# Laying the rows of x, of the experts' results and of the output 64 to a partition in DRAM, in a four-layer graph and mixture-of-experts kernel

## The edit

Three arrays in DRAM are numbered by partition first: row p * 64 + (2 * graph + tile) in place of row graph * 256 + tile * 128 + p. They are the input x, `rows_out` (within each choice) and the output. The 8 rows that a transfer moves for one partition are then 4 KB in one piece, where they were 8 pieces of 512 bytes. The host rearranges x before the launch and the output after it. The target row numbers of the scatter, which a GpSimd iota makes, follow the new order. The number of DMA instructions, the bytes of each and all arithmetic on the engines stay.

```diff
@@ route
                 for k in range(CHOICES):
-                    made(pool.iota(target[:, :, :, k * TILES:(k + 1) * TILES], [[NODES, GRAPHS], [P, TILES]], base=k * TOKENS, channel_multiplier=1))
+                    made(pool.iota(target[:, :, :, k * TILES:(k + 1) * TILES], [[TILES, GRAPHS], [1, TILES]], base=k * TOKENS, channel_multiplier=GRAPHS * TILES))
@@ combine
-        yt = rows_out[0:CHOICES * TOKENS, :].rearrange("(k j v t p) d -> k j v p t d", k=CHOICES, v=2, t=UNIT, p=P)
-        ot = out.rearrange("g n d -> (g n) d").rearrange("(j v t p) d -> j v p t d", v=2, t=UNIT, p=P)
+        yt = rows_out[0:CHOICES * TOKENS, :].rearrange("(k p j v t) d -> k j v p t d", k=CHOICES, v=2, t=UNIT, p=P)
+        ot = out.rearrange("p (j v t) d -> j v p t d", v=2, t=UNIT)
@@ setup
-                xt = d["x"].rearrange("g (t p) d -> p (g t) d", p=P)
+                xt = d["x"]
@@ kernel
-        "x": v["x"],
+        "x": c(v["x"].reshape(GRAPHS * TILES, P, D).transpose(1, 0, 2)),
-    out = nc.dram_tensor("out", (GRAPHS, NODES, D), F32, kind="ExternalOutput").ap()
+    out = nc.dram_tensor("out", (P, GRAPHS * TILES, D), F32, kind="ExternalOutput").ap()
-    return r.results[0]["out"]
+    return c(r.results[0]["out"].transpose(1, 0, 2)).reshape(GRAPHS, NODES, D)
```

## The computation

```python
def reference(x, adj, ...):          # x (32, 256, 128), adj (32, 256, 256)
    x = x + _L0_gnn_ref(_layernorm(x), adj, ...)    # adj @ x, W1, rmsnorm, silu, W2
    x = x + _L0_ffn_ref(_layernorm(x), route_id, ...)
    x = x + _L1_gnn_ref(_layernorm(x), adj, ...)    # 8 heads of attention over adj
    x = x + _L1_ffn_ref(_layernorm(x), ...)
    return x

def _L1_ffn_ref(x, Wr, W1s, b1s, W2s, b2s, W1p, b1p, W2p, b2p):
    shared = gelu(x @ W1s + b1s) @ W2s + b2s
    rw = softmax(x @ Wr)
    topw, topi = top_k(rw, 2)
    topw = topw / sum(topw)
    mask = sum(one_hot(topi, 8) * topw[..., None], axis=-2)
    priv = gelu(einsum('bsd,edf->bsef', x, W1p) + b1p) @ W2p + b2p
    return shared + einsum('bsed,bse->bsd', priv, mask)
```

## Where the time went without the edit

| what | value |
|---|---|
| time, median of 3 runs | 1578.2 us |
| time of the profiled execution | 1575.3 us |
| its span in the profile | 1573.5 us |
| PE busy | 1364.9 us (87%) |
| DVE busy | 1095.7 us (70%) |
| ACT busy | 1009.6 us (64%) |
| POOL busy | 572.5 us (36%) |
| DMA queue q1 (SyncE's), 63.21 MB | 14.9% of 16 engines' span |
| DMA queue q10 (ScalarE's), 5.90 MB | 1.4% |
| DMA queue q0 (the scatters), 17.91 MB | 3.7% |
| loads of f_y, 16 of 512 KB | 5.8 us from issue to landing (median) |
| loads of X, 8 of 512 KB | 7.3 us |
| stores of the output, 8 of 512 KB | 4.7 us |

### Its profile

The page is one execution under the profiler, slowest core; times in us unless marked ns, Lnnn a source line. Parts: engine busy times, 40 slices in busy tenths (PEclk is TensorE's granted clock), DMA queues, the critical chain, the costliest instruction groups (busy, mean ns, idle before and its releaser), DMA issues. The chain is left out here.

```text
span 1573.5 us, 40109 instructions
## 1 busy us (share of the span) xinstructions
PE 1364.9 (87%) x9480; PEld 1174.5 (75%) x9481; DVE 1095.7 (70%) x4371; ACT 1009.6 (64%) x2903; POOL 572.5 (36%) x885
## 2 busy tenths in 40 slices
PE   2999979999679999999999999787888499999940
PEld 1777769999548887877787888677777499999940
DVE  3999965665489998989898999566655344444435
ACT  0766646666469999999999999644443244444433
POOL 3877721111412111211111100067767355555530
PEclk9999989999879999999999999989989799999985
DMA  7323210000111001110101110061111322222239
GB/s 217 104 93 93 80 31 2 0 0 0 35 37 31 25 25 28 37 26 24 25 24 27 28 25 12 32 160 45 44 42 43 72 72 69 72 69 72 70 87 264
DMA packets 104622, 88.25 MB, mean 56 GB/s; under 512 B 10294, under 2 KB 89014, under 8 KB 104374
## 3 DMA queue, kind: packets, MB, share of 16 engines
q1 hardware_dynamic: 85286, 63.21, 14.9%
q0 software_dynamic: 8704, 17.91, 3.7%
q10 hardware_dynamic: 10512, 5.90, 1.4%
HBM read 56.50 MB, written 24.20 MB: 51 GB/s over the span
## 5 line engine op out<-in xcount | busy, mean ns | idle before, releaser
L890 PE MATMUL c_po<-c_V,c_ET 128*128 128x128 f32 x2048 | 275.2, 277 | 3.9 <-DVE c_z L691 1.3
L795 ACT ACTIVATE c_E<-c_L,c_shift 128x256 f32<-128x256 f32 x512 | 259.6, 518 | 0.0
L890 PEld LDWEIGHTS c_po<-c_V,c_ET 128*128 128x128 f32 x2048 | 248.6, 192 | 12.2 <-DVE c_z L691 6.6
L1535 ACT ACTIVATE e_hT<-e_ph,e_b 128x256 f32<-128x256 f32 x288 | 118.9, 471 | 171.0 <-PE e_ph L1565 170.2
L660 DVE CUSTOM_DVE_ANT_0 c_L<-c_pk,c_mask 128x256 f32<-128x256 f32 x512 | 206.3, 414 | 4.8 <-PE c_pk L848 4.5
L691 DVE SCALAR_TENSOR_TENSOR c_z<-c_po,c_inv,c_z 128x128 f32<-128x128 f32 x448 | 155.3, 347 | 46.3 <-ACT c_E L795 18.5
L667 DVE SCALAR_TENSOR_TENSOR c_L<-c_L 128x512 f32<-128x512 f32 x256 | 170.4, 675 | 2.3 <-PE c_pk L848 1.3
L781 ACT COPY c_ET<-c_pe 128x512 f32<-128x512 f32 x256 | 149.4, 584 | 32.7 <-PE c_pe L104 31.5
L1517 POOL DMA_INDIRECT rows_out<-e_y,e_to x144 | 140.3, 974 | 57.2 <-issue 57.2
L756 POOL TENSOR_TENSOR c_ve<-c_mv,lneps 128x2 f32<-128x2 f32 x32 | 16.0, 500 | 388.6 <-DVE c_mv L717 388.6
L104 PE MATMUL c_pe<-ident,c_E 128*128 128x128 f32 x1024 | 153.6, 273 | 0.0
(11 more groups left out here) (219 smaller groups left out, 2763.9 us busy)
## 6 DMA issues: line engine op xcount, KB each, us to landing
e_xg<-rows_in SPq DMA_DIRECT2D x72, 129.0 KB
a_AT<-in_adjT SPq DMA_DIRECT2D x32, 256.0 KB, 2.6
WC<-in_WrT SPq DMA_DIRECT2D x32, 256.0 KB, 2.8
c_AN<-in_adj SPq DMA_DIRECT2D x32, 256.0 KB, 2.8
f_y<-rows_out SPq DMA_DIRECT2D x16, 512.0 KB, 5.8
X<-in_x SPq DMA_DIRECT2D x8, 512.0 KB, 7.3
out<-X ACTq DMA_DIRECT2D x8, 512.0 KB, 4.7
c_queriesT<-c_qkT SPq DMA_DIRECT2D x32, 96.0 KB
```

Of the source, the lines that this page charges most:

```text
L795: act.activation(E[par(g)][:, t, h, :], L[par(g)][:, t, h, :], ACT.Exp, bias=shift[par(g)][:, n:n + 1], accum_out=total[par(g)][:, n:n + 1 ...
L890: mm = nc.tensor.matmul(p_o[i % 2][:, c:c + D], ET[w % 2][:, (2 * k + m) * P:(2 * k + m + 1) * P], V[par(g)][:, m, n % HEADS, :], start=(m ...
```

## Timing with the edit

The kernel now needs 0.64% less time.

The kernel after took 1566.4 us (median of 4 runs, 1564.3 to 1570.9), the kernel before, run beside it, 1576.7 us. The ratio is 0.9936, with a 95% interval from 0.9907 to 0.9964: 0.64% faster, about 10 us, between 6 and 15.

What follows compares the result with a forecast made beforehand. DMA engines were taken to limit the combine stage, and SyncE's issues of x to hold the start. 1578.2 - 6 - 4 gave about 1568 us, leaned to 1567 us, range 1559 to 1574.

Steps and rivals of the forecast that it cites:

- 4 us from the start: Start: seven x issues no longer hold the setup block's end, and adjacency loads come earlier; 4 us gained in all.
- 6 from the combine stage: Combine stage: f_y loads 6 us less, last store about 1 us, minus 1 us for a load waiting on the vector engine.
- The first step: Start: with an eighth of the pieces, SyncE's x issues no longer hold the block's end, which moves up 3.3 us.
- The second step: Start: adjacency loads stand behind the same 4 MB of x, so they come earlier too; start counted as 4 us.
- 25.4 us x 258 / 337: Combine stage: four f_y loads scaled by full DMA rates, 258 to 337 GB/s, giving 19.4 us, 6 us less.
- The last store: End of the kernel: the output's last store, which stands bare, gives about 1 us.
- 1 us for waits on VectorE: Combine stage: 1 us taken off the gain for a load that begins to wait for the vector engine.
- The other side, slower scatters: Experts' stage: scattered rows 32 KB apart cost 0.2 us per 72 slots, 14 us, giving 1583 us; slower by over 0.3%: 0.05.

## Looking back

### Why the prediction was right

I had forecast 1567 us, 4 us from the start and 6 from the combine stage, and the time was 1566.4 us. Both ends gained, one of them for a reason that was half wrong and the other by a smaller amount. That the forecast was hit to within a microsecond is in part luck. It started from 1578.2 us, while the kernel before took 1576.7 us beside the change, and its terms add up to 10 us, where the two ends show 8.55 us in the traces. The timed runs show 10.1 us by the ratio, with an interval from 6 to 15. By the ratios x alone was 3.1 us faster, the experts' results alone 3.0 us faster and the output alone 0.8 us slower, each with an uncertainty of 2 to 3 us. That is 5.3 us together. About one microsecond more is the output's beside loads in long pieces; what is left of the difference from 10.1 us is no larger than the uncertainty.

**The main cause.** The kernel is faster because loads and stores that were made of pieces of 512 bytes are now made of pieces of 4 KB, and it pays at the two ends, where an engine waits for them. When all rows stayed in the new order in memory but the f_y tiles were spaced so that the loads fell back into pieces of 512 bytes, the four loads on the chain of waits took 25.1 us in place of 22.0 (kernel before: 25.4), the combine stage 49.8 us in place of 46.4, and the ratio to the kernel before went from 0.9936 (0.9907 to 0.9964) to 0.9966 (0.9951 to 0.9981), a step that the timed runs alone don't make certain. The new layout of x alone gave a ratio of 0.998 (0.9966 to 0.9994), that of the experts' results alone 0.9981 (0.9963 to 0.9998), that of the output alone 1.0005 (0.9991 to 1.002).

**The start, predicted 4 us, measured 4.25 at the first matmul (27.26 to 23.01 us).** The first step was right: SyncE needed 14.52 us to issue seven loads of x, a single issue took up to 4.7 us, and the setup block could not end before 18.9 us although VectorE was done at 15.1. The issues now take 4.09 us and the block ends when VectorE is done, at 15.1 us. The second step, that the adjacency loads come earlier still because they stand behind the 4 MB of x, failed. With SyncE held in the block until all of x had landed, the first adjacency tile was still 4.9 us on its way, as in the kernel after, and the first matmul at 28.87 us. From the end of the block to the first matmul the kernels need nearly the same, whatever lies in the queues: 8.4 us before (18.85 to 27.26), 7.95 after (15.06 to 23.01), 7.9 with SyncE held (20.94 to 28.87), and 7.6 with short pieces and half of x moved behind the adjacency (16.62 to 24.18). Nor is 4.25 us the gain to the hundredth: in the three kernels that load x as the kernel before does the block ended at 18.6 to 19.1 us and the first matmul came at 27.0 to 27.65, in the three that load it as the kernel after does at 15.1 to 15.8 and 23.0 to 24.0. In the mean the gain is 3.7 us, of which 3.4 are the block's end. The rest is made of two parts. SyncE comes to the adjacency load 1.9 us after the block's end in place of 2.9, mostly because one issue of 128 KB right behind those of x takes 0.33 us in place of 1.3; and the tile itself then needs 5.1 us in place of 4.5.

**The combine stage, predicted 6 us, measured 4.3 (50.7 to 46.4 us).** The step that failed is the term "25.4 us x 258 / 337": it scaled the whole time of the four loads with the rate of the DMA engines, and got 19.4 us; they took 22.0. The ratio of the rates was right, though both rates were sized too low. The windows of 2 us show it (columns: stretch, us, DVE busy, clock, DMA share, GB/s). The kernel before:

```profile
1523.00:1525.00 2.00, 0.00 (x0) 0.50 0.23 59
1525.00:1527.00 2.00, 0.00 (x0) 0.50 1.16 328
...
1539.00:1541.00 2.00, 1.10 (x5) 0.50 1.21 290
1541.00:1543.00 2.00, 1.75 (x6) 0.50 1.21 294
...
1549.00:1551.00 2.00, 0.06 (x1) 0.50 1.21 298
1551.00:1553.00 2.00, 2.00 (x8) 0.50 1.21 290
```

The kernel after:

```profile
1523.00:1525.00 2.00, 0.00 (x0) 0.50 0.56 117
1525.00:1527.00 2.00, 0.00 (x0) 0.50 1.01 408
...
1543.00:1545.00 2.00, 1.76 (x5) 0.50 0.78 242
1545.00:1547.00 2.00, 0.28 (x1) 0.50 1.03 422
1547.00:1549.00 2.00, 0.66 (x3) 0.50 1.00 406
1549.00:1551.00 2.00, 1.64 (x7) 0.50 0.87 354
1551.00:1553.00 2.00, 2.00 (x5) 0.50 0.28 111
1553.00:1555.00 2.00, 1.97 (x6) 0.50 0.80 164
```

Over all such windows in which the engines are full (DMA share from 1.08 up before, where it reaches 1.21, and from 1.00 up after), they move 290 to 346 GB/s before (mean 309) and 397 to 422 after, with one window at 334 (mean 401). That is 0.77, the ratio that I had taken from 258 and 337. But a load has a part that doesn't shrink with it: the first loads are issued at 1522.85 us in both kernels, and in the window up to 1525 us the engines carry little, 59 and 117 GB/s. Taking 2 us of each of the four loads as such a part, I estimate 8 + 17.4 x 0.77 = 21.4 us, near the 22.0 measured. So the loads on the chain gave 3.4 us, where the term gives 6. The last store ends 3.1 us after its issue begins, in place of 3.6 (1569.91 to 1573.5 us before, 1566.13 to 1569.2 after): half a microsecond, where I had written one. The other work on the chain got 0.4 us shorter, where I had taken off 1 us for waits on VectorE. 3.4, 0.5 and 0.4 us make the 4.3.

A faster DMA engine also meets the two buffers. A load of unit n can't be issued before the addition of unit n - 2 is done, and with the quicker pieces both buffers are full before that: at 1551 to 1553 us VectorE is busy for the whole window and the DMA engines are idle for most of it. The stage moves 12.57 MB in both kernels (248 GB/s for 50.7 us, 271 for 46.4). At the mean rates of full windows that is, as an estimate, 41 us of work before and 31 after: about 9 us less, of which 4.3 reached the end. The rest became idle time of the DMA engines, whose share of the stage fell from 0.94 to 0.74. The Trainium skill, DMA: Bandwidth & Descriptors, section Specifications, puts the ceiling of the SBUF side at 435 GB/s; the highest window here, 422, stays under it. The same section gives 512 bytes as the smallest transfer at line rate, and by that rule the change would have brought nothing; the measurement decides against it.

Cheaper stores by themselves left the stage at 50.4 us, no less than executions differ by (50.7 and 51.0 us with the old stores and loads), though each lands after 3.7 us in place of 4.7; the loads in short pieces still hold the DMA share at 0.91.

**The other side, slower scatters, did not come.** I had feared 0.2 us more for each of 72 slots. The experts' stage took 265.8 to 266.2 us between its first and last output matmul in the four kernels with the results in the new order, and 264.8 to 266.2 us in the four with the old order.

**What is left open.** The profiled executions of after, of the kernel with the padded tiles and of the one with SyncE held needed 174.6 to 175.2 us for the first stage, with a granted clock of 0.95 in the mean of the stretch from 23 to 60 us, where the kernel before and the one with the new x alone had 173.1 and 172.7 us, both with that clock at 1.00. All three kernels that have the new x and the new output together show this early fall, and none of the other five. So it may belong to the change and cost it about 1.5 us; with one execution of each this is not shown. And two executions, of after and of the one with SyncE held, had a routing stage of 194.2 and 194.3 us where the six others had 191.5 to 191.7, at the same mean clock of 0.93. The kernel with the padded tiles has the whole new layout and took 191.5 us, so the layout alone doesn't bring the second loss. Why the clock fell so early, and whether it does so in most runs, is not shown.

### What to carry to other kernels

Where loads stand on the path, look at the length of the contiguous run on both sides, not at the size of the transfer: transfers of 512 KB made of 512-byte runs went at 309 GB/s in the mean of full windows, of 4 KB runs at 401, and a padded tile in SBUF was enough to lose it. Scale only the part of a load in which bytes flow, and not its first 2 us or so; and count such a gain only as far as the buffers allow the next load to be issued. The work of the DMA engines fell by an estimated 9 us here and the time of the stage by 4.3. And see whether the engine that issues many descriptors holds a block's end: its issue time is a cost of its own, apart from the bytes.

### What the runs showed of the hardware that was not expected

- The time of one DMA issue on SyncE is not fixed: for seven loads of the same 512 KB it was 507 to 4707 ns (median 1775) with 512-byte pieces and 444 to 860 ns (median 505) with 4 KB pieces. It depends on what was issued before: one and the same load of 128 KB of weights, the next behind them, took 1.26 to 1.33 us to issue in three kernels with short pieces of x and 0.33 to 0.34 us in three with long ones.
- The loads of x looked worse after the change, 10.1 us from issue to landing in the median in place of 7.3, because they were issued earlier, all within 4.09 us, and wait for one another; the stretch from 4 to 18 us moved 367 GB/s in place of 303.
- The DMA share by itself misleads across piece sizes: 1.21 stood beside 290 GB/s with short pieces, 1.03 beside 422 GB/s with long ones.
